# Running-sum decays in a chunked scan: the sums by matmul, the mask as a matmul, a per-partition bias in the exponential

## The edit

The running sums of `da` are made once per half, by five matmuls, into rows 0 to 3 (high part, one row per tile) and 32 to 35 (low part) of `sums`; a second copy, negated and with positions on partitions, is `less_sum`. `seg` becomes a matmul that spreads a row of `sums` over the partitions, plus one that adds -1e30 above the diagonal, and the exponential takes `less_sum` as its bias, so it is issued per head. `cum` takes two matmuls instead of four. The score is copied by ScalarE without a mask. The cut below leaves out declarations, signals and constants.

```diff
+            def running_sums(at):
+                b = bank.of("next", "sums")
+                pe.wait_ge(*da_done.at(at))
+                pe.wait_ge(*bank.emptied(at.plus(-1), "next", "sums"))
+                for m in range(HEADS):
+                    mm = nc.tensor.matmul(banks[b][0:SUMS, m * P:(m + 1) * P], da[:, m], upto[:, :], start=True, stop=True)
+                mm.then_inc(bank.filled_sem[b], 1)
+                b = bank.of("next", "back")
+                pe.wait_ge(*bank.emptied(at.plus(-1), "next", "back"))
+                nc.tensor.matmul(banks[b][:, 0:HEADS * TILES], upto[:, :], da[:, :, 0:TILES], start=True,
+                                 stop=True).then_inc(bank.filled_sem[b], 1)
...
+                pe.wait_ge(*sum_hi_done.at(at))
+                pe.wait_ge(*sum_lo_done.at(at))
                 for t in range(TILES):
-                    pe.wait_ge(*da_upto_done.at(at, t))
-                    rows = [part_[:, t].rearrange("p h i -> p (h i)") for part_ in da_upto]
                     b = bank.of("seg", t)
                     pe.wait_ge(*bank.emptied(at, "seg", t))
-                    nc.tensor.matmul(banks[b][:, :], after_r[:, :], rows[0], start=True, stop=False)
-                    nc.tensor.matmul(banks[b][:, :], after_r[:, :], rows[1], start=False, stop=True).then_inc(bank.filled_sem[b], 1)
+                    nc.tensor.matmul(banks[b][:, :], tile_row[:, t], sums[:, :, :].rearrange("k h i -> k (h i)"),
+                                     start=True, stop=False)
+                    nc.tensor.matmul(banks[b][:, :], ident_r[:, :], never_r[:, :].unsqueeze(1).broadcast_to((P, HEADS, P)),
+                                     start=False, stop=True).then_inc(bank.filled_sem[b], 1)
                     b = bank.of("cum", t)
                     pe.wait_ge(*bank.emptied(at, "cum", t))
-                    for n, (part_, odd) in enumerate((x, o) for o in range(2) for x in da_upto):
-                        mm = nc.tensor.matmul(banks[b][:, 0:PAIRS * P], own_rows[:, odd], part_[:, t, odd::2],
-                                              start=(n == 0), stop=(n == 3))
+                    for odd in range(2):
+                        mm = nc.tensor.matmul(banks[b][:, 0:PAIRS * P], own_cols[:, t, odd], sums[:, odd::2],
+                                              start=(odd == 0), stop=(odd == 1))
                     mm.then_inc(bank.filled_sem[b], 1)
...
                     turn(at.plus(1), "q", xn, xq_done)
                     x_early(at.plus(1))
+                    running_sums(at.plus(1))
                 output(TILES - 1)
...
+            def sums_high(at):
+                b = bank.of("next", "sums")
+                act.wait_ge(*bank.filled(at.plus(-1), "next", "sums"))
+                act.wait_ge(*bank.filled(at.plus(-1), "cum", TILES - 1))
+                act.wait_ge(*sum_lo_done.at(at.plus(-1)))
+                act.activation(sum_hi[LOW:, :], banks[b][LOW:SUMS, :], ACT.Copy).then_inc(sum_hi_done.sem, 1)
+                act.activation(sums[0:TILES].rearrange("k h i -> k (h i)"), banks[b][0:TILES, :],
+                               ACT.Copy).then_inc(sum_hi_done.sem, 1)
...
-                    act.activation(decay[:, t].rearrange("p h i -> p (h i)"), banks[b][:, :], ACT.Exp).then_inc(decay_done.sem, 1)
+                    for m in range(HEADS):
+                        ins = act.activation(decay[:, t, m], banks[b][:, m * P:(m + 1) * P], ACT.Exp, bias=less_sum[:, m, t:t + 1])
+                    ins.then_inc(decay_done.sem, 1)
...
+                def score_out(t):
+                    b = bank.of("score", t)
+                    act.wait_ge(*bank.filled(at, "score", t))
+                    act.wait_ge(*(att_done.at(at, t - 2) if t > 1 else att_done.at(at.plus(-1), TILES - 2 + t)))
+                    act.activation(scm[:, t % 2], banks[b][:, P:2 * P], ACT.Copy).then_inc(scm_done.sem, 1)
...
                 for t in range(TILES):
+                    if t == 0:
+                        score_out(0)
                     if t < TILES - 1:
                         gates(at, t + 1)
+                        score_out(t + 1)
...
                     convolved(at.plus(1), range(early))
+                    sums_high(at.plus(1))
...
-                    for dst, src in zip(da_upto, (da_hi, da_lo)):
-                        ins = pool.tensor_tensor(dst[:, t], upto[:, :].unsqueeze(1).broadcast_to((P, HEADS, P)),
-                                                 src[:, t].bitcast(F32).unsqueeze(2).broadcast_to((P, HEADS, P)), ALU.mult)
...
-                dve.tensor_copy(da_hi[:, :, :], da[:, :, :]).then_inc(da_hi_done.sem, 1)
...
+                for c0 in (0, LOW):
+                    ins = dve.tensor_tensor(da[:, :, c0:c0 + TILES].rearrange("p h t -> p t h"), dts[:, :, :],
+                                            a_bc[:, :].unsqueeze(1).broadcast_to((P, TILES, HEADS)), ALU.mult)
+                ins.then_inc(da_done.sem, 1)
+
+            def sums_low(at):
+                b = bank.of("next", "sums")
+                dve.wait_ge(*sum_hi_done.at(at, 0))
+                dve.tensor_tensor(sums[LOW:].rearrange("k h i -> k (h i)"), banks[b][LOW:SUMS, :], sum_hi[LOW:, :].bitcast(F32),
+                                  ALU.subtract).then_inc(sum_lo_done.sem, 1)
+                b = bank.of("next", "back")
+                dve.wait_ge(*bank.filled(at.plus(-1), "next", "back"))
+                dve.wait_ge(*decay_done.at(at.plus(-1)))
+                dve.tensor_scalar(less_sum[:, :, :].rearrange("p h t -> p (h t)"), banks[b][:, 0:HEADS * TILES], -1.0, None,
+                                  ALU.mult).then_inc(less_sum_done.sem, 1)
...
                     dve.wait_ge(*bank.filled(at, "score", t))
-                    dve.tensor_tensor(scm[:, t % 2], banks[b2][:, P:2 * P], upto[:, :], ALU.mult).then_inc(scm_done.sem, 1)
                     dve.wait_ge(*decay_done.at(at, t))
+                    dve.wait_ge(*scm_done.at(at, t))
...
+                if more:
+                    sums_low(nxt)
                 self_rms(dve, at, TILES - 1)
                 if more:
                     other_taps(nxt, groups[0])
```

More of the change, by code:

```diff
@@ L27 @@
 SIXTH = 1.0 / 6.0
+NEVER = -1e30
 class Place:
@@ L137, in build @@
         upto = sb("upto", [P, P])
-        after = sb("after", [P, P])
+        never = sb("never", [P, P])
         ones = sb("ones", [P, P])
-        after_r = sb("after_r", [P, P], F32R)
-        own_rows = sb("own_rows", [P, 2, P], F32R)
+        ident_r = sb("ident_r", [P, P], F32R)
+        never_r = sb("never_r", [P, P], F32R)
+        LOW = 32
+        SUMS = LOW + TILES
+        tile_row = sb("tile_row", [SUMS, TILES, P], F32R)
+        own_cols = sb("own_cols", [SUMS, TILES, 2, P], F32R)
         minus_half = sb("minus_half", [P, 2 * TILES])
@@ L177, in build @@
         dts = sb("dts", [P, TILES, HEADS])
-        da = sb("da", [P, TILES, HEADS])
-        da_hi = sb("da_hi", [P, TILES, HEADS], F32R)
-        da_lo = sb("da_lo", [P, TILES, HEADS], F32R)
+        da = sb("da", [P, HEADS, SUMS])
+        sum_hi = sb("sum_hi", [SUMS, HEADS * P], F32R)
+        sums = sb("sums", [SUMS, HEADS, P], F32R)
+        less_sum = sb("less_sum", [P, HEADS, TILES])
         arena = sb("arena", [P, 3 * TILES * HEADS * P])
         part = TILES * HEADS * P
-        da_upto = [sb("da_upto_hi", [P, TILES, HEADS, P], F32R), sb("da_upto_lo", [P, TILES, HEADS, P], F32R)]
         decay = arena[:, 0:part].rearrange("p (t h i) -> p t h i", t=TILES, h=HEADS)
@@ L269, in build @@
             jobs.append((("next", "x", m), turns.pop(0)))
+        jobs.append((("next", "sums"), own[0]))
+        jobs.append((("next", "back"), own[1]))
         job("sumsq", TILES - 1)
@@ L280, in build @@
         raw_out_flat = g[:, :, :, :].rearrange("p a h i -> p (a h i)")
+        sel = gsq[:, :, :, :].rearrange("p a h i -> p (a h i)")[0:SUMS, 0:TILES * P].rearrange("p (t i) -> p t i", t=TILES)
         raw_gate = arena[:, a_gate:a_up].rearrange("p (m d) -> p m d", m=FT)
@@ L330, in build @@
         a_exp = sem("a_exp")
+        sums_set = sem("sums_set")
         waited = sem("waited")
@@ L359, in build @@
         da_done = signal("da_done", 1)
-        da_hi_done = signal("da_hi_done", 1)
-        da_lo_done = signal("da_lo_done", 1)
+        sum_hi_done = signal("sum_hi_done", 2)
+        sum_lo_done = signal("sum_lo_done", 1)
+        less_sum_done = signal("less_sum_done", 1)
         groups = [(0, 1), (2, 3, 4)]
@@ L404, in build @@
         xq_done = signal("xq_done", 1)
-        da_upto_done = signal("da_upto_done", TILES)
         att_done = signal("att_done", TILES)
@@ L414, in build @@
         gsum_done = signal("gsum_done", TILES)
-        bank.read_by = {("next", "dt"): (dtr_done, 1, 0)}
+        bank.read_by = {("next", "dt"): (dtr_done, 1, 0), ("next", "sums"): (sum_lo_done, 1, 0),
+                        ("next", "back"): (less_sum_done, 1, 0)}
         for n, m in enumerate(x_order):
@@ L568, in _ @@
```

(60 more changed lines are left out.)

## The program it belongs to

```python
dA = dtc * A
cum = jnp.cumsum(dA, axis=2)
seg = cum[:, :, :, None, :] - cum[:, :, None, :, :]
decay = jnp.where(tri[None, None, :, :, None], jnp.exp(seg), 0.0)
scores = jnp.einsum('bcin,bcjn->bcij', Cc, Bc)
att = scores[..., None] * decay * dtc[:, :, None, :, :]
y_intra = jnp.einsum('bcijh,bcjhp->bcihp', att, xc)
...
y_inter = jnp.einsum('bcln,bclh,bchpn->bclhp', Cc, jnp.exp(cum), prev_states)
```

## Baseline

| what | value |
|---|---|
| time, median of 3 (lowest to highest) | 2661.09 us (2659.88 to 2664.22) |
| the profiled execution: time, span | 2663.89 us, 2662.1 us |
| busy share: PE, weight loads, VectorE (DVE) | 90%, 77%, 81% |
| busy share: ScalarE (ACT), GpSimd (POOL) | 46%, 67% |
| granted TensorE clock, mean | 0.984 |
| chain that ended last: DVE, PE, issue, POOL, ACT | 37%, 35%, 18%, 7%, 0% |

### Its profile

One profiled execution on the slowest core, in us unless ns is written; L12 is line 12 of the kernel. 1 busy time (PEld: TensorE's weight loads), 2 busy tenths in 40 slices (PEclk: granted clock), 3 DMA queues, 4 the chain that ended last, 5 costly groups with the idle time before them and its releaser, 6 DMA issues.

```text
span 2662.1 us, 41967 instructions
## 1 busy us (share of the span) xinstructions
PE 2394.5 (90%) x13122; PEld 2048.4 (77%) x13122; DVE 2164.3 (81%) x3873; ACT 1222.4 (46%) x2356; POOL 1794.9 (67%) x1538
## 2 busy tenths in 40 slices
PE   0799999999999999999999999999999999999999
PEld 0688787877777778787777778778887778878777
DVE  7878888778888787878778978788888878887886
ACT  0544454544455544455444455434445444445443
POOL 1278666677766677666677766677666776766785
PEclk9999999999999999999999999999999999999999
DMA  2000000000000000000000000000000000000000
GB/s 82 5 21 1 20 20 20 20 18 3 20 20 20 20 16 4 20 20 20 20 8 12 20 20 20 20 8 12 20 20 20 20 4 16 20 20 20 20 1 21
DMA packets 44241, 47.27 MB, mean 18 GB/s; under 512 B 3820, under 2 KB 39408, under 8 KB 44144
## 3 DMA queue, kind: packets, MB, share of 16 engines
q1 hardware_dynamic: 42104, 45.82, 5.7%
q10 hardware_dynamic: 2040, 0.54, 0.1%
HBM read 21.19 MB, written 16.78 MB: 14 GB/s over the span
## 4 chain that ended last, share of the span: by engine, by line
DVE 37%; PE 35%; issue 18%; POOL 7%; DMA 1%; DVEq 1%; SPq 0%; ACT 0%; POOLq 0%; ACTq 0%
PE bank L654 10%; PE bank L535 6%; DVE both L1227 4%; DVE xv L1060 4%; DVE hv L1257 4%; DVE xv L1076 3%; DVE hs L1246 3%; DVE hv L1243 3%; PE bank L545 2%; PE bank L663 2%; POOL att L981 2%; POOL ce L986 2%; DVE u_in L1355 2%; POOL xv L903 2%; PE bank L587 1%
## 5 line engine op out<-in xcount | busy, mean ns | idle before, releaser
L1227 DVE SCALAR_TENSOR_TENSOR both<-xraw,cw,both 128x512 f32<-128x512 f32 x480 | 424.7, 956 | 40.8 <-issue 38.3
L654 PE MATMUL bank<-wdown_t,ht 128*128 128x256 f32 (+1 forms) x1536 | 381.8, 390 | 59.2 <-DVE u_in L1358 36.6
L654 PEld LDWEIGHTS bank<-wdown_t,ht 128*128 128x128 f32 (+1 forms) x1536 | 276.4, 189 | 153.2 <-issue 92.2
L545 PE MATMUL bank<-wgu_hi,xqt_hi 128*128 128x352 f32 x1024 | 344.0, 336 | 0.0
L545 PE MATMUL bank<-wgu_lo,xqt_hi 128*128 128x352 f32 x1024 | 334.1, 326 | 0.0
L545 PE MATMUL bank<-wgu_hi,xqt_lo 128*128 128x352 f32 x1024 | 333.9, 326 | 0.0
L786 ACT ACTIVATE he<-hv 128x704 bf16<-128x704 f32 x128 | 100.8, 787 | 439.3 <-POOL hv L941 439.3
L941 POOL TENSOR_TENSOR hv<-hv,hrs 128x704 f32<-128x704 f32 x128 | 177.7, 1388 | 165.0 <-DVE hrs L1253 161.2
L890 POOL TENSOR_TENSOR rstd<-ve,minus_half 128x4 f32<-128x4 f32 x32 | 32.5, 1015 | 351.9 <-DVE ve L1048 351.9
L852 ACT ACTIVATE ht<-bank 128x512 f32<-128x512 f32 (+2 forms) x384 | 116.4, 380 | 302.6 <-PE bank L644 302.6
L663 PE MATMUL bank<-wout_t,g 128*128 128x256 f32 x1024 | 252.6, 389 | 0.0
(11 more groups left out here) (182 smaller groups left out, 6312.7 us busy)
## 6 DMA issues: line engine op xcount, KB each, us to landing
u_in<-in_L_attn_u SPq DMA_DIRECT2D x32, 512.0 KB, 3.5
out<-u_in SPq DMA_DIRECT2D x32, 512.0 KB, 2.9
c<-both SPq DMA_DIRECT2D x64, 128.0 KB, 2.3
arena<-in_L_attn_in_proj_w SPq DMA_DIRECT2D x1, 1152.0 KB
hv<-in_L_ffn_w_down SPq DMA_DIRECT2D x1, 704.0 KB
arena<-in_L_ffn_w_gate SPq DMA_DIRECT2D x1, 640.0 KB
arena<-in_L_ffn_w_up SPq DMA_DIRECT2D x1, 640.0 KB
g<-in_L_attn_out_proj_w SPq DMA_DIRECT2D x1, 512.0 KB
```

The costliest lines, as they stand in the source:

```text
L545: mm = nc.tensor.matmul(banks[b][:, 0:FH], x[:, k, t * P:(t + 1) * P], wt[:, k, c0:c0 + FH], start=(n == 0), stop=(n == 3 * KT - 1))
L654: nc.tensor.matmul(banks[b][:, DIM:2 * DIM], ht[0:w, t % 2, k, :], wdown_t[0:w, k, :], start=(k == 0), stop=(k == FT - 1))
L1227: dve.scalar_tensor_tensor(out=xc[:, m, :], in0=xraw[:, m, j:j + BLOCK], scalar=cw[:, m, j:j + 1], in1=xc[:, m, :], op0=ALU.mult, op1=ALU. ...
```

## Timing with the edit

Run time went up by 4.7%.

The changed kernel takes 2786.28 us (median of 4 runs, 2782.75 to 2789.83) against 2661.62 us for the kernel before on the same chip: a ratio of 1.0468, interval 1.0447 to 1.0488. That is 124.7 us more, 3.9 us in each of the 32 halves, and lies above the forecast range.

A forecast was written before the change was run, and what follows sets the result against it. The turn between half-sequences was taken as bound by TensorE's projections, ScalarE's evacuations and exponentials, then VectorE. +1.0 and -0.7 us gave +0.3 us per pair, some 5 us over 16 pairs, plus 2 us setup: 2668 us, range 2622 to 2710.

The forecast's parts named there:

- The seg and cum stage gets cheaper, since the cum matmuls halve: TensorE's matmuls for the decays: the cum matmuls halve; no separate size was given.
- The first score, copied behind ScalarE's other work, holds VectorE 1.5 us later: Turn between half-sequences: the first score, now copied by ScalarE behind its other work, delays VectorE by 1.5 us.
- In every other half, where VectorE pauses 2.7 us ahead of its nine taps, the gain shows in part, as 0.7 us: Every other half, VectorE pausing 2.71 us before its taps: gates waited for the taps, so the gain partly shows, -0.7 us.
- A delay of VectorE's first tile reaches the end of the half in full: Behind the turn VectorE runs almost without a gap, so a delay of its first tile reaches the end in full.
- Six taps fall from 7.21 to 4.0 us once GpSimd leaves, and the gain is hidden: VectorE's first six taps: 7.21 to 4.0 us, 3 us gained but hidden; gates come about 1.1 us later.
- The running sums cost TensorE 1.1 us: TensorE, ahead of the last projections: four full-precision products of 128 columns and a small one add 1.1 us.
- A narrow exponential costs 0.25 us: ScalarE's sixteen narrow exponentials replacing four of 0.60 us: 0.25 us each, 0.5 us more a tile, 2 us a half.
- rival price of 0.20 us: ScalarE: a narrow exponential costs 0.20 us, 0.8 us less in each of 32 halves, giving 2642 us.
- Dropping the masks gives back 0.5 us later in the half: VectorE no longer masks the score (0.28 us on VectorE): masks dropped give back 0.5 us.

## Afterwards

### Why the prediction missed

The forecast was 2668 us, with a range of 2622 to 2710; the kernel took 2786.28.

**The main cause is that the seg and cum stage, TensorE's matmuls for the decays, alternates weights of 36 and of 128 rows.** Each change costs 0.2 us, as the new weight load starts only with its own matmul: a tile of the stage took 1.09 us with two changes and 0.69 without. In 22 of 29 halves the granted TensorE clock then fell from 1.00 to 0.50, so that the 24 matmuls of the first feed-forward gates took 6.0 us instead of 3.8. The same kernel with zero rows added, so that all these weights have 128 rows, took 2681.63 us: 104.7 of the 124.7 us are gone. The Trainium skill, TensorEngine Tiling (Array Packing), Key Properties, says that "Changing tiling mode (not just tile) drains the TensorE". The trace fits that with the 0.2 us at a change, though no record here names the mode of a matmul.

**The second part is where the score's copy stands, and it is needed for most of the loss.** The copy was moved to ScalarE behind the evacuation of the z projections, four copies and a rounding, and VectorE waits for it in order: VectorE's product behind the first score began 4.11 us after the start of the last of these evacuations in each of 29 halves, so any delay of TensorE's z projections, which follow the first gates' matmuls, reached VectorE. With the copy put back on VectorE alone the kernel took 2687.41 us, 98.9 us less; with both edits it took 2656.49, 129.8 us less. So either edit alone removes about four fifths of the loss, and the two costs share most of their time.

The steps of the forecast, one by one:

- *The seg and cum stage gets cheaper, since the cum matmuls halve.* This step failed. It went by the number of matmuls and put nothing down for the weights or the clock. In the kernel before, the stage took 4.0 us without its wait for VectorE, in halves in which the clock held (5.86 less 1.84). In the changed kernel it took 4.6 us where the clock held and 5.3 where it fell; with weights of one height 2.8. A half in which the clock fell lasted 85.0 us, the others 81.7, that is 3.3 us in 22 of 29 halves, or by estimate some 80 us over 32 halves.
- *The first score, copied behind ScalarE's other work, holds VectorE 1.5 us later.* The mechanism was right, and the size was near where the clock held: there VectorE's product behind the first score began 1.7 us later than before. Where the clock fell it was 4.4 us. The forecast took ScalarE to be behind by its own work only, while the copy also had to wait for TensorE's z projections. With weights of one height the delay was 0.4 us.
- *In every other half, where VectorE pauses 2.7 us ahead of its nine taps, the gain shows in part, as 0.7 us.* It did not show: where the clock held, six of these halves lasted 81.7 us against 80.4 before. With both edits they lasted 79.9, so 0.5 us of it came there.
- *A delay of VectorE's first tile reaches the end of the half in full.* Right: where the clock fell, 4.4 us at the first score became 4.8 at the end of the half, and 1.7 became 1.5 where it held.
- *Six taps fall from 7.21 to 4.0 us once GpSimd leaves, and the gain is hidden.* Right: 4.06 us, and the feed-forward gates on ScalarE still came 0.5 us later than before (22.6 against 22.1 us into the half), where 1.1 was forecast.
- *The running sums cost TensorE 1.1 us.* Somewhat low: the chain that ended last shows 0.99 us for the four products and 0.33 for the small one.
- *A narrow exponential costs 0.25 us.* Right: within a tile they start 0.25 us apart. The forecast put a tile at 0.5 us more than the one wide exponential of 0.60, where four at 0.25 make 0.4; four took 1.14 us or more from the first start to the last end. The rival price of 0.20 us did not hold.
- *Dropping the masks gives back 0.5 us later in the half.* It gave 0.1 or nothing: from the first score to the next half 51.5 us before, 51.4 where the clock held.

With weights of 128 rows the kernel took 2681.63 us, which lies in the range, 13.6 us above the forecast. That is in part luck: the delay of the first score was smaller there than forecast (0.4 against 1.5 us), while the gains from the masks and from every other half were smaller too. The kernel that also has the score on VectorE is 0.22% faster than before, so what the change saves, 313 us of GpSimd's work among it, came to 5.9 us net of what it adds.

### What to carry to other kernels

Price a matmul on TensorE with the one before it: where weights of 36 rows followed weights of 128 or the other way round, the load did not hide (0.2 us each time), and the profile showed it as idle time of PEld ahead of a load that starts together with its matmul. The kernel before had this sign already, at the score's matmul with weights of 64 rows behind 128 (0.17 us idle), so the profile before can be searched for it. Padding the rows with zeros removed it here, at 2681.63 us. Grouping the matmuls by height removed it within the group, but made the first result ready last, and the kernel took 2722.46 us. Before moving a small copy to an engine with low busy share, look at what stands ahead of it in that engine's order and which engine that work waits for.

### What was not expected of the hardware

The granted clock fell to half without a gap in the matmul records (2.00 us busy in each 2.00 us), in a stretch in which weight loads were busy 0.97 of 2.00 us. It was low at the first gates' matmuls in 22 of 29 halves of one execution and in 18 of 29 with the score on VectorE, and in none with weights of one height or with the 36-row matmuls grouped. In the kernel before it fell as well, in 11 of 29 halves, behind TensorE's wait in the seg and cum stage; it was back for the gates' matmuls (3.8 us), and these halves lasted 80.3 us against 80.1 of the others. So the fall cost next to nothing there. What decides in which halves it falls was not found out.

A weight load of 36 rows and 128 columns took 0.18 us and one of 128 rows 0.19: fewer rows save next to nothing in the load. The Trainium skill, TensorE: Matmul & The Clock Gate, Part 2, has the time of a load scale with its columns and not with its rows. The trace agrees: a load of 128 rows and 36 columns, in the running sums, took 0.11 us.
